# Other ticks for 38 entries of the order tables of a fused attention and mixture-of-experts block

### What does this kernel compute?

```python
xn = layernorm(x)                                   # x: (4, 1024, 128)
# attention
q, k, v, gate = split(xn @ w_attn);  q, k = rope(q), rope(k)
log_G = cumsum(log_sigmoid(6.906768 + gate), axis=1)
s = einsum('bthd,bshd->bhts', q, k) / 8             # 16 heads, 1024 x 1024, d = 64
logits = where(tril, 2 * log(abs(s) + 1e-30) + log_G[t] - log_G[s], -inf)
a = exp(logits - max(logits))
y = (a @ v) / (sum(a) + 1e-6)
y = (y - mean(y)) / sqrt(var(y) + 1e-9) * ln_w      # over d
attn = y @ w_proj
# experts
h = layernorm(xn) * ln_g + ln_b
gates, idx = softmax(top2(h @ Wr));  xe = scatter of h to 7 x 366 slots
ye = (silu(xe @ W1[e]) * (xe @ W3[e])) @ W2[e];  routed = scatter-add of gates * ye
shared = (silu(h @ W1s) * (h @ W3s)) @ W2s
out = x + attn + routed + shared
```

### What does the change do?

The diff:

```diff
--- before.py
+++ after.py
@@ -55,14 +55,14 @@
 POOL_FIRST = [("norm", 38.88, 32.76, 0, 3, 1), ("scatter", 170.28, 4.09, 0, EARLY, 1),
               ("select", 294.1, 6.18, 0, 2, 1), ("k", 159.29, 8.22, 0, 2, 1),
               ("q", 232.63, 8.35, 0, 2, 1)]
-PE_AT = [(37.72, 'ss', 0), (67.72, 'wp', 0), (68.61, 'wp', 1), (2.88, 'xe', 0), (10.38, 'up', 0), (10.98, 'up', 1), (19.08, 'up', 2), (32.45, 'up', 3), (33.97, 'up', 4), (38.85, 'up', 5), (45.84, 'up', 6), (45.85, 'up', 7), (53.18, 'down', 0), (-25.42, 'k', 0), (-20.62, 'k', 1), (-19.97, 'q', 0), (-16.69, 'q', 1), (-13.67, 'v', 0), (5.29, 'v', 1)]
-ACT_AT = [(15.27, 'nt', 0), (27.7, 'nt', 1), (-1.8, 'decay', 0), (-0.92, 'decay', 1), (0.43, 'decay', 2), (10.28, 'decay', 3), (35.85, 'sq', 0), (28.66, 'sq', 1), (10.61, 'xe', 0), (21.13, 'up', 0), (23.78, 'up', 1), (25.45, 'up', 2), (45.43, 'up', 3), (62.53, 'down', 0), (-21.92, 'k', 0), (-20.49, 'k', 1), (-10.98, 'q', 0), (-10.23, 'q', 1), (-7.23, 'v', 0), (9.88, 'v', 1), (6.96, 'square', 0), (7.5, 'square', 1), (14.68, 'square', 2), (15.16, 'square', 3), (15.26, 'square', 4), (15.77, 'square', 5), (7.99, 'weigh', 0), (8.07, 'weigh', 1), (13.69, 'weigh', 2), (14.95, 'weigh', 3)]
-DVE_AT = [(29.51, 'scales', 0), (31.4, 'scales', 1), (36.84, 'scales', 2), (63.26, 'wp', 0), (63.3, 'wp', 1), (30.1, 'up', 4), (30.39, 'up', 5), (43.42, 'up', 6), (43.45, 'up', 7), (-27.66, 'k', 0), (-27.53, 'k', 1), (-16.89, 'q', 0), (-16.71, 'q', 1), (-7.07, 'scale', 0), (-5.98, 'scale', 1), (0.98, 'scale', 2), (2.91, 'scale', 3), (2.27, 'top', 0), (4.08, 'top', 1), (4.93, 'top', 2), (5.56, 'top', 3), (7.87, 'top', 4), (12.43, 'top', 5), (12.68, 'top', 6)]
-POOL_AT = [(53.03, 'combine', 0), (76.29, 'combine', 1), (84.1, 'combine', 2), (-9.73, 'select', 0), (-9.23, 'select', 1), (-9.12, 'select', 2), (5.57, 'select', 3), (0.72, 'heavy', 0), (4.98, 'heavy', 1), (5.64, 'heavy', 2), (9.49, 'heavy', 3), (69.16, 'norm', 0), (55.0, 'norm', 1), (-21.65, 'k', 0), (-13.19, 'k', 1), (-12.54, 'q', 0), (-10.24, 'q', 1)]
+PE_AT = [(33.04, 'ss', 0), (67.54, 'wp', 0), (68.61, 'wp', 1), (2.88, 'xe', 0), (10.02, 'up', 0), (10.53, 'up', 1), (19.08, 'up', 2), (32.11, 'up', 3), (33.6, 'up', 4), (38.85, 'up', 5), (45.84, 'up', 6), (45.85, 'up', 7), (53.18, 'down', 0), (-29.49, 'k', 0), (-20.62, 'k', 1), (-19.98, 'q', 0), (-15.94, 'q', 1), (-13.67, 'v', 0), (4.45, 'v', 1)]
+ACT_AT = [(15.27, 'nt', 0), (27.63, 'nt', 1), (-1.8, 'decay', 0), (-0.92, 'decay', 1), (0.43, 'decay', 2), (10.28, 'decay', 3), (35.85, 'sq', 0), (31.72, 'sq', 1), (10.61, 'xe', 0), (21.13, 'up', 0), (23.78, 'up', 1), (25.68, 'up', 2), (42.14, 'up', 3), (64.57, 'down', 0), (-21.92, 'k', 0), (-20.49, 'k', 1), (-10.98, 'q', 0), (-10.33, 'q', 1), (-7.63, 'v', 0), (9.88, 'v', 1), (6.96, 'square', 0), (7.5, 'square', 1), (13.28, 'square', 2), (15.16, 'square', 3), (15.26, 'square', 4), (15.77, 'square', 5), (7.99, 'weigh', 0), (8.07, 'weigh', 1), (12.35, 'weigh', 2), (15.15, 'weigh', 3)]
+DVE_AT = [(29.51, 'scales', 0), (32.56, 'scales', 1), (36.84, 'scales', 2), (63.26, 'wp', 0), (63.3, 'wp', 1), (30.1, 'up', 4), (30.89, 'up', 5), (43.42, 'up', 6), (43.45, 'up', 7), (-33.06, 'k', 0), (-27.53, 'k', 1), (-16.89, 'q', 0), (-16.71, 'q', 1), (-7.07, 'scale', 0), (-5.98, 'scale', 1), (-1.04, 'scale', 2), (2.98, 'scale', 3), (2.97, 'top', 0), (4.08, 'top', 1), (4.93, 'top', 2), (5.56, 'top', 3), (5.97, 'top', 4), (12.43, 'top', 5), (12.68, 'top', 6)]
+POOL_AT = [(55.82, 'combine', 0), (74.55, 'combine', 1), (76.76, 'combine', 2), (-9.73, 'select', 0), (-9.23, 'select', 1), (-9.12, 'select', 2), (5.43, 'select', 3), (0.72, 'heavy', 0), (0.73, 'heavy', 1), (7.25, 'heavy', 2), (9.49, 'heavy', 3), (68.51, 'norm', 0), (55.49, 'norm', 1), (-21.69, 'k', 0), (-16.38, 'k', 1), (-12.54, 'q', 0), (-10.24, 'q', 1)]
 SCATTER_AT = [18 * c / 5 for c in range(64 - EARLY)]
 GATES_AT = [SCATTER_AT[32 - EARLY] - 1]
 SP_FIRST = [("row", 0), ("swapk", 0), ("swapq", 0), ("keys", 0)]
-SP_AT = [(26.0, 'tops', 0), (33.34, 'rows', 0), (-26.51, 'swapk', 0), (-25.12, 'swapq', 0), (-21.73, 'keys', 0), (-21.74, 'row', 0), (-10.42, 'weights', 0), (-6.32, 'weights', 1), (34.86, 'roots', 0), (36.65, 'spread', 0)]
+SP_AT = [(18.5, 'tops', 0), (24.24, 'rows', 0), (-26.51, 'swapk', 0), (-25.12, 'swapq', 0), (-21.66, 'keys', 0), (-22.28, 'row', 0), (-20.51, 'weights', 0), (-9.16, 'weights', 1), (34.86, 'roots', 0), (36.5, 'spread', 0)]
 LOAD_AT = [20 * EXPERT_PAIRS[-1] + 76 + b for b in range(B)]
 ADD_AT = [LOAD_AT[c // 2] + 14 + c % 2 for c in range(2 * B)]
 STORE_AT = [max(ADD_AT[2 * b + 1], 20 * (8 * b + 7) + 64) + 6 for b in range(B)]
```

### What does the profiler show before the change?

The page is one execution under the profiler, slowest core; times in us unless marked ns, Lnnn a source line. Parts: engine busy times, 40 slices in busy tenths (PEclk is TensorE's granted clock), DMA queues, the critical chain, the costliest instruction groups (busy, mean ns, idle before and its releaser), DMA issues.

```text
span 1069.7 us, 22031 instructions
## 1 busy us (share of the span) xinstructions
PE 941.8 (88%) x8487; PEld 661.7 (62%) x8487; DVE 810.0 (76%) x1503; ACT 682.6 (64%) x1141; POOL 600.6 (56%) x520
## 2 busy tenths in 40 slices
PE   4999989979898989999897989898998989898962
PEld 2675566656565756566665666665766666666642
DVE  5678648878888897778795868688777879686962
ACT  2343458767576767677586677677667768678730
POOL 0311429677767787655565574747366556556441
PEclk9999999999999999989998989899998999999985
DMA  9301213252525252614434342634252443434137
GB/s 264 88 1 45 55 47 90 64 114 49 125 50 124 48 124 73 133 46 99 109 72 97 76 99 67 142 68 107 72 132 55 102 107 77 103 80 94 42 56 197
DMA packets 92792, 96.00 MB, mean 90 GB/s; under 512 B 26605, under 2 KB 77677, under 8 KB 92560
## 3 DMA queue, kind: packets, MB, share of 16 engines
q1 hardware_dynamic: 87616, 91.92, 36.3%
q0 software_dynamic: 5072, 2.67, 1.8%
HBM read 49.47 MB, written 14.50 MB: 60 GB/s over the span
## 4 chain that ended last, share of the span: by engine, by line
PE 49%; DMA 17%; ACT 11%; DVE 9%; SPq 8%; issue 3%; POOL 1%; POOLq 0%; ACTq 0%; DVEq 0%
PE PS L570 15%; PE PS L748 12%; PE PS L778 9%; DMA Kt<-Kt 7%; DMA U<-H_d 6%; ACT U L924 6%; SPq L448 3%; SPq L499 3%; PE PS L613 2%; PE PS L616 2%; PE PS L623 2%; DMA SQ<-R_d 2%; ACT U L850 2%; ACT AX L924 1%; DVE PS L1349 1%
## 5 line engine op out<-in xcount | busy, mean ns | idle before, releaser
L748 PE MATMUL PS<-Qt,Kt 64*128 64x256 f32 (+1 forms) x2560 | 318.0, 394 | 64.7 <-DMA Kt<-Kt 36.6
L748 PEld LDWEIGHTS PS<-Qt,Kt 64*128 64x128 f32 x2560 | 251.3, 204 | 124.2 <-issue 36.8
L924 ACT ACTIVATE U<-PS,ESG,ES 128x512 f32<-128x512 f32 x288 | 206.7, 790 | 128.0 <-PE PS L748 116.7
L778 PE MATMUL PS<-U 128*64 128x256 f32 (+1 forms) x1920 | 202.2, 358 | 8.2 <-POOL U L1473 4.5
L778 PEld LDWEIGHTS PS<-U 128*64 128x64 f32 x1920 | 133.2, 137 | 77.9 <-issue 9.6
L1462 POOL TENSOR_TENSOR U<-U,consts 128x512 f32<-128x512 f32 x96 | 124.4, 1296 | 91.0 <-DMA U<-U 90.3
L1343 DVE TENSOR_TENSOR PS<-U 128x512 f32<-128x512 f32 x64 | 74.6, 1165 | 66.6 <-POOL U L1473 56.6
L1479 POOL TENSOR_SCALAR_AFFINE_SELECT U<-U 128x256 f32<-128x256 f32 x128 | 53.4, 420 | 113.2 <-ACT U L850 112.6
L1473 POOL TENSOR_TENSOR U<-U 128x768 f32<-128x768 f32 x41 | 76.2, 1858 | 61.6 <-ACT U L913 61.5
L1523 POOL TENSOR_TENSOR U<-U,SQ 128x1024 f32<-128x1024 f32 x32 | 77.8, 2430 | 54.6 <-DMA SQ<-R_d 54.6
L1349 DVE TENSOR_TENSOR PS<-U,PS 128x512 f32<-128x512 f32 x144 | 99.8, 693 | 7.6
(11 more groups left out here) (181 smaller groups left out, 1456.7 us busy)
## 6 DMA issues: line engine op xcount, KB each, us to landing
U<-U SPq DMA_DIRECT2D x192, 128.0 KB
U<-H_d SPq DMA_DIRECT2D x32, 512.0 KB
SQ<-R_d SPq DMA_DIRECT2D x64, 256.0 KB, 7.3
Kt<-Kt SPq DMA_DIRECT2D x32, 256.0 KB
U<-in_w SPq DMA_DIRECT2D x21, 256.0 KB, 4.8
acc<-in_x SPq DMA_DIRECT2D x4, 512.0 KB, 5.4
ye_d<-SQ SPq DMA_DIRECT2D x4, 512.0 KB, 7.4
R_d<-U SPq DMA_DIRECT2D x16, 128.0 KB
```

The costliest lines, as they stand in the source:

```text
L748: mm = te.matmul(bank[:, 256 * n:256 * n + 256 - lo], Kt[u % 2][(ki + hd) % 2][rows, 128 * j:128 * j + 128], Qt[p % 2][m // 2][rows, 256 * ...
L778: mm = te.matmul(P[4][64 * hd:64 * hd + 64, c + lo:c + 256], vt, A[s % NA][:, o:o + 256 - lo], start=begins and n == 0, stop=ends and n == 1)
L924: sq = s.activation(A[n % NA].rearrange("p (a n t) -> p n a t", a=2, n=2)[:, t], PS[:, first:first + 1024].rearrange("p (a n t) -> p n a t ...
```

### How long did it take before?

| | before |
|---|---|
| median of three runs | 1071.44 us |
| profiled execution, its own time | 1071.44 us |
| span of the profiled execution | 1069.7 us |
| TensorE matmuls busy | 941.8 us (88%) |
| VectorE busy | 810.0 us (76%) |
| ScalarE busy | 682.6 us (64%) |
| GpSimd busy | 600.6 us (56%) |
| mean granted TensorE clock | 0.953 of full speed |
| chain that ended last | PE 49%, DMA 17%, ACT 11%, DVE 9%, SPq 8% |

### What happened to the run time?

Slower: a run takes 1.0% more time than it did.

The changed kernel takes 1080.82 us (median of six runs, 1078.47 to 1087.89) against 1071.27 us for the kernel before beside it (six runs, 1065.46 to 1074.74). The ratio is 1.0104, with a 95% interval of 1.0061 to 1.0147: slower, by about 1%. (The tables differ in 44 entries; the 38 of the title is a miscount.)

The account below looks back on a forecast made before the run. It took TensorE's stop for the keys once per unit to be set by the DMA queue's order; only ScalarE's square counted, other terms 0: 1071.4 - 2.4 = 1069.0 us, range 1062 to 1077.

Parts of the forecast that it names:

- The rotation of the second half of the keys: GpSimd, ahead of `select` 3: 1 to 2 us earlier, but behind a queue 2.1 us later still: 0.
- The change of unit is set by SyncE's queue: TensorE idles 2.70 us for keys ready at 791.12; their copy leaves the queue at 793.20, an order left but for one load.
- VectorE makes the first key product ahead of `scales`: VectorE, ahead of `scales` part 0, part 1 after the second key product: up to 2 us of shift absorbed, 0.
- ScalarE's square behind the q copies: `sq` 1 (1.05 us): second pair's swap about 1 us sooner, a seventh reaching TensorE in each of 16 units, -2.4 us.
- The strongest way to the other side: VectorE's key product awaits ScalarE's copy, 2 us beyond idle time in a third of 15 units: 1081 us; slower given 0.25.

### Why was the prediction wrong, and what made the kernel slower?

**The measured cause.** The changed order tables put one GpSimd job, the rotation of the second half of the keys (two operations of some 1.3 us), into the time in which VectorE runs six dependent operations of 0.2 us that end in the roots of the normalisation (part 2 of the job `scales`, once in each unit of two pairs of heads). With that one job put back, the changed kernel takes the time of the kernel before (1072.68 against 1072.76 us, ratio 1.0001, 0.9972 to 1.0031), and with VectorE's or ScalarE's table put back instead it stays at 1.010 and 1.011 of it. While GpSimd's operation runs, a small VectorE operation lasts until that one is over: 2.00 and 1.18 us in place of 0.19 and 0.22 us. In the first three units of the changed kernel the six together take 3.9 to 4.5 us, where the kernel before has 1.2, 2.7 and 1.2 us.

The Trainium skill, "SBUF — State Buffer", section "Who interferes with whom", has a rule for this: a VectorE instruction with two inputs in SBUF contends with a GpSimd instruction that reads SBUF, for a port pair that is an exclusive lock. The stretched operations here have two such inputs each, and all 68 of them in the seven traces end 0.04 to 0.09 us after a GpSimd operation, so the traces agree. Which of the two came first does not come out of the recorded starts: the operation of 2.00 us started 0.66 us ahead of the GpSimd operation that held it. Beside GpSimd's indirect scatter, which ran between the two halves of the rotation, they kept their 0.19 us.

**How it reached TensorE.** The queue of SyncE issues its DMAs in a fixed order, and the store of the roots stands ahead of the q swap (which exchanges halves of rows for the rotation), the decay row and the copy of the keys, whose landing lets TensorE start the next unit's scores. Late roots therefore hold all of them, though their data are ready: the swap went out 3.07, 3.12 and 2.62 us after its last q copy ahead of pairs 4, 6 and 8, against 0.03, 1.86 and 0.06 us in the kernel before. The differences sum to 6.9 us, and TensorE's lag (how much later than in the kernel before it makes the same score product) grew in these three changes of unit by 1.3, 1.1 and 2.6 us, 5.0 us in all. The chain of waits of the changed kernel shows the way ahead of pair 8 (start, us, what; L1398 and L1405 are two of the six small operations, L1408 the transpose behind them, L491 the store of the roots, L448 the swap, L423 the row, L466 the key copy, L748 the scores):

```profile
334.23 2.01 DVE SM L1398
...
336.50 1.20 DVE U L1405
...
337.71 0.46 DVE U L1408
...
338.19 0.33 SPq L491
...
338.61 0.51 SPq L448
...
343.81 0.98 SPq L423
...
344.83 1.49 SPq L466
...
346.37 10.08 DMA Kt<-Kt
...
356.58 1.61 PE PS L748 x5
```

It runs from the stretched operations over the roots, the swap, the row and the key copy, 10.08 us in flight, to the first scores. In the kernel before the same operations last 0.20 us at L1398 and 0.23 us at L1405, and the scores start at 349.33: 7.25 us earlier, where TensorE had been 4.6 us behind. What the kernel does with the queue's order changed and the rotation left was not tried; that the lateness travels by the queue is read from the traces.

**What the clock added.** Part of the lag came behind the stops, at a lower granted clock of TensorE. Stretches of the kernel before and of the changed one, after the stop ahead of pair 10 (window, length in us; busy times by engine; granted clock, DMA share, GB/s):

```profile
402.50:407.80 5.30, 4.45 (x42) 3.89 (x42) 3.20 (x5) 3.71 (x6) 4.91 (x5) 1.00 0.01 0
```

```profile
410.50:417.80 7.30, 6.92 (x42) 6.09 (x44) 3.08 (x5) 4.10 (x6) 5.53 (x5) 0.56 0.01 0
```

TensorE had idled 2.60 us for the keys in the first and 3.62 us in the second, and 42 products took 4.45 us at the full 2.4 GHz, and 6.92 us at a clock of 0.56, most of the stretch at the lower level of 1.2 GHz. The lag grew there by 2.0 us. After the stop ahead of pair 8 the clock was 0.76 before and 0.64 after, and the lag grew by 1.1 us. But the length of the stop does not settle the clock behind it. In the kernel before, stops of 2.30 and 2.70 us (ahead of pairs 12 and 24) were followed by a clock of 0.53 over the next 7 us, and in the changed kernel one of 2.69 us (pair 24) by 0.76. So these 3.1 us are read from one trace of each kernel, and no run shows that the longer stops brought them. Over the runs the mean granted clock was 0.948 in the changed kernel (seven runs), 0.952 with the rotation put back (ten) and 0.955 in the kernel before (19). Among those 19, a mean clock lower by 0.01 went with some 6 us more; by that, as an estimate, some 4 us of the loss go with the lower clock.

**Why only three units were hit.** From pair 9 on GpSimd also has the job `heavy` 1, a product of scores with the decays, and in the changed order it stands ahead of the rotation and waits for ScalarE. In unit 10 it starts at 794.11 after a wait of 3.03 us, and the rotation only at 795.88, when the small operations (791.81 to 793.15) are over; they take 1.17 us. In the kernel before with this rotation alone moved, past `heavy` 1 as well, the small operations took 3.0 to 5.3 us in units 4 to 13 and the kernel took 1090.58 us.

**The steps of the prediction.**

- *The rotation of the second half of the keys comes 1 to 2 us earlier and neither costs nor brings anything, since the queue is later still.* This is the step that failed. It asked only whether the keys would be ready in time. The job's other effect, that it blocks VectorE while it runs, had no term in the sum; with the job put back the whole measured loss, about 10 us, is gone. The shift was also larger than said in the units that matter: against TensorE the rotation came 4.5, 2.6 and 2.4 us earlier ahead of pairs 4, 6 and 8.
- *The change of unit is set by SyncE's queue, which issues the key copy 2.1 us after the keys are ready.* The queue was the right place to look, and the keys had that margin. The margin that was used up is another, which the prediction did not read: that of the roots, which stand in the same queue. In the change of unit that it read they were stored 2.3 us before the swap, but 0.4 us before it ahead of pairs 6 and 8, and there the swap went out as soon as the roots' issue was over. One change of unit was taken for all fourteen.
- *VectorE makes the first key product ahead of `scales`; up to 2 us are absorbed.* Right in size: with VectorE's table put back the kernel still took 1082.40 us. In unit 2 VectorE waited 0.86 us for the copy on ScalarE, and part 2 of `scales` began no later for it, against TensorE, than before.
- *ScalarE's square behind the q copies brings 1 us to the second pair, and a seventh of it to TensorE, -2.4 us.* The first half holds at pair 25, the one that was read: the swap came 9.70 us after the first score of pair 24, against 10.76 us before. Over the units 1 to 15 it does not: 9.53 us on average against 9.60 us. And in the kernel before TensorE did not stand ahead of the first scores of these second pairs, so there was no wait to shorten. All changes but the rotation together give a ratio of 1.0001; no gain is seen, though the interval (0.9972 to 1.0031) does not rule out one of 2.4 us.
- *The strongest way to the other side: 1081 us, by VectorE standing still ahead of `scales`.* The time was hit by luck, as the reason was another: VectorE did stand longer, but inside `scales` part 2 and because of GpSimd.
- *The forecast of 1069.0 us, 1062 to 1077 us.* The measured 1080.82 us lie outside the range. A change of many orders on five engines at once deserved a longer upper side.

**What stays open.** The profiled run of the changed kernel has 1.4 us of its lag before the first score and 4.2 us more behind the first score of pair 30 (8.2 us there, 12.4 us at the end). Both are of the size by which runs of one kernel differ, and no run was made for them. Nor was it tried to keep the rotation and move the small operations. Whether the lower clock comes from the change is open as well.

### What carries over to other kernels?

Before moving a GpSimd operation that reads SBUF, look at what VectorE does at its new time: a chain of short dependent VectorE operations with two SBUF inputs stretches by up to the whole GpSimd operation for each of them that meets one, and a scatter more or less ahead of it (1 us) can decide whether they meet, as it did in one unit here. Read the margin of a handover in every stage of the kernel, since 2.3 us in one stage were 0.4 us in another. In a DMA queue with a fixed order, an item whose data come late holds those behind it whose data are ready; whether another order of this queue helps was not tried here.

### What did the runs show of the hardware?

- VectorE operations of 128x32 elements with two inputs in SBUF, which last 0.18 to 0.22 us alone, were stretched to 0.7 to 2.1 us beside a GpSimd `tensor_tensor` of 1.3 to 1.8 us in 68 cases of the seven traces, and each ended 0.04 to 0.09 us after such an operation. Whether one was held is not read off the recorded starts: operations that started 0.03 to 0.21 us ahead of GpSimd's kept their 0.2 us, while ten that started 0.34 to 0.73 us ahead, with a scatter still running on GpSimd, were held to the end of the operation that followed the scatter. Spans on GpSimd are rough in a profile, so which of them truly came first stays open.
- Beside GpSimd's indirect scatter (0.98 to 1.02 us) the same operations kept their 0.2 us, but for those ten.
- In the stretch behind a stop of TensorE 42 products took 6.92 us at a granted clock of 0.56 and 4.45 us at 1.00. The stops ahead were 3.62 and 2.60 us long, but stops of 2.30 and 2.70 us were followed by 0.53 elsewhere: their length alone does not tell the clock.
